# Edge records scattered from 128 partitions with a last column of 34, in a two-layer graph network

**Trace summary.** The page is one execution under the profiler, slowest core; times in us unless marked ns, Lnnn a source line. Parts: engine busy times, 40 slices in busy tenths (PEclk is TensorE's granted clock), DMA queues, the critical chain, the costliest instruction groups (busy, mean ns, idle before and its releaser), DMA issues. The chain is left out here.

```text
span 3184.1 us, 41658 instructions
## 1 busy us (share of the span) xinstructions
PE 2723.6 (86%) x12633; PEld 1448.9 (46%) x12633; DVE 1879.3 (59%) x3044; ACT 1431.0 (45%) x3459; POOL 1605.9 (50%) x1477
## 2 busy tenths in 40 slices
PE   1579999299999999999999978889995999899956
PEld 0443333144444444444444447533332438687733
DVE  6522234388888888888888867534445410555522
ACT  0102221287787787787777751023332102155410
POOL 5768788566767776767777611257771000000023
PEclk9689999599999999999999988999997999899968
DMA  3341112477777777777777733098895100000345
GB/s 90 87 121 23 31 23 53 157 251 235 244 247 244 242 245 248 235 248 245 240 244 251 234 103 141 1 354 324 316 328 154 59 2 1 3 1 0 116 147 174
DMA packets 195864, 514.33 MB, mean 162 GB/s; under 512 B 53575, under 2 KB 71477, under 8 KB 195769
## 3 DMA queue, kind: packets, MB, share of 16 engines
q0 software_dynamic: 116432, 334.82, 33.5%
q1 hardware_dynamic: 79337, 178.29, 16.3%
HBM read 544.20 MB, written 46.96 MB: 186 GB/s over the span
## 5 line engine op out<-in xcount | busy, mean ns | idle before, releaser
L810 POOL DMA_INDIRECT edge_at_d<-table_d,edge_ids x360 | 475.6, 1321 | 166.6 <-issue 91.6
L818 POOL DMA_INDIRECT edge_at_s<-table_s,edge_ids x360 | 368.3, 1023 | 205.9 <-ACT edge_scaled L989 105.6
L674 POOL DMA_INDIRECT records<-records_rec,records_slot x330 | 404.4, 1225 | 107.0 <-issue 97.2
L989 ACT ACTIVATE edge_scaled<-edge_at_s,edge_rec 128x256 f32<-128x256 f32 x1080 | 449.3, 501 | 0.0
L901 PE MATMUL edge_sums<-edge_msg,edge_spread 128*125 128x512 f32 x720 | 385.3, 617 | 15.6 <-DVE edge_msg L1115 6.8
L2632 POOL MEMSET switch_none<- 16x128 f32 x1 | 0.2, 194 | 630.5 <-POOLq L1573 630.5
L902 PE MATMUL edge_sums<-edge_scaled,edge_spread 128*125 128x384 f32 x720 | 292.4, 488 | 0.0
L1083 DVE TENSOR_TENSOR edge_ww<-edge_wb,edge_wa_sb 128x1024 f32<-128x1024 f32 x180 | 219.8, 1221 | 24.4 <-ACT edge_wa_sb L976 17.8
L902 PEld LDWEIGHTS edge_sums<-edge_scaled,edge_spread 128*125 128x125 f32 x720 | 135.7, 189 | 175.1 <-issue 175.1
L838 PE MATMUL edge_turn<-k_ident,edge_at_s 128*128 128x128 f32 x1080 | 140.1, 281 | 85.5 <-DVE edge_at_s L1060 84.2
L1060 DVE TENSOR_TENSOR edge_at_s<-edge_at_s,edge_at_d 128x1536 f32<-128x1536 f32 x90 | 158.3, 1759 | 93.0 <-DMA edge_at_s<-table_s,edge_ids 92.5
(11 more groups left out here) (429 smaller groups left out, 5471.6 us busy)
## 6 DMA issues: line engine op xcount, KB each, us to landing
experts_mat<-in_L_ffn_w_dram SPq DMA_DIRECT2D x54, 1024.0 KB, 8.4
ffn_mat<-in_L_ffn_w_dram SPq DMA_DIRECT2D x42, 1024.0 KB, 8.7
sw_switch<-in_L_ffn_expert_w_dram SPq DMA_DIRECT2D x16, 1024.0 KB, 7.9
edge_rec<-records SPq DMA_DIRECT2D x90, 80.0 KB
records_rec<-in_edges_dram POOLq DMA_DIRECT2D x10, 644.5 KB, 5.5
edge_at_d<-table_d,edge_ids POOLq DMA_INDIRECT x360
edge_at_s<-table_s,edge_ids POOLq DMA_INDIRECT x360
records<-records_rec,records_slot POOLq DMA_INDIRECT x330, 2.8
```

The costliest lines, as they stand in the source:

```text
L674: pool.indirect_dma_start(out=self.records, out_offset=bass.IndirectOffsetOnAxis(ap=self.slot[:, n:n + 1], axis=0), in_=self.rec[:, b, f, ...
L810: pool.indirect_dma_start(out=at_d[:, rd, j, :], out_offset=None, in_=table_d, in_offset=bass.IndirectOffsetOnAxis(ap=ids[:, rr, j, 0:1], ...
L818: pool.indirect_dma_start(out=at_s[:, rs, j, :], out_offset=None, in_=table_s, in_offset=bass.IndirectOffsetOnAxis(ap=ids[:, rr, j, 1:2], ...
L989: done = act.activation(scaled[:, c % 2, j, m, :, :], units[:, 1 + m:5:3 - m, :], ACT.Copy, scale=rec[:, c % RINGR, j, 33 + m:34 + m])
```

**Old kernel.**

- time, median of 3 (lowest, highest): 3199.89 us (3199.2, 3203.4)
- the profiled execution: time, span: 3185.9 us, 3184.1 us
- granted TensorE clock, mean: 0.941
- busy of the span: TensorE, VectorE, ScalarE, GpSimd: 86%, 59%, 45%, 50%
- 6 scatters of the placing stage; next stage starts: 36.7 to 45.3 us; 47.6 us
- edge ends arrive, VectorE reads them: issued 3.9 us, read at 9.0 us
- 330 scatters, first start to last start: 36.7 to 567.3 us
- last stores of the node tables issued; mixer starts: 184.1 us; 184.6 us
- a scatter, from issue to landing, median: 2.8 us

**Task.**

```python
edge_index = jnp.stack([src, dst])                       # 41250 edges
xn = _layernorm(x, axis=-1)
x = x + _L0_gnn_ref(xn, edge_attr_4, edge_attr_32, edge_index, ...) + _L0_mix_ref(xn[None], ...)[0]
x = x + _L0_ffn_ref(_layernorm(x, axis=-1)[None], ...)[0]
xn = _layernorm(x, axis=-1)
x = x + _L1_gnn_ref(xn, edge_index, ...) + _L1_mix_ref(xn[None], ...)[0]
x = x + _L1_ffn_ref(_layernorm(x, axis=-1)[None], ...)[0]

def _L0_gnn_ref(x, edge_sh, edge_attr, edge_index, ...):
    edge_dst, edge_src = (edge_index[0], edge_index[1])
    ...
    edge_feat = merge_irreps(out0, out1)
    out = jax.ops.segment_sum(edge_feat, edge_dst, num_segments=old_x.shape[0])
```

**Change tried.** The edges are laid on 128 partitions, 322 to a partition, and the 34 that are left over form a column 323 on 34 partitions. The other 94 places of that column get the node number N, whose block lies beyond the ten; their row becomes about 2^20, and the scatter has a bounds check that leaves such rows out. So there are 323 scatters of up to 128 records, nine loads of the buffers bring 33 columns and the last brings 25 and the rest, and the mixer has 243 of them. The two lists of ends come in four transfers in place of two, of which the last two wait for VectorE to fill the last column.

```diff
--- before.py
+++ after.py
@@ -382,10 +382,12 @@
 
 GROUP = 512
 GTILES = GROUP // 128
-EF = E // P
+EF, REST = E // 128, E % 128
+COLS = EF + 1
 GROUPS = (E + TILES * (GROUP - 1)) // GROUP
 REC = 40
-ECH, ECHUNKS = 33, EF // 33
+ECH = 33
+ECHUNKS = (COLS + ECH - 1) // ECH
 AHEAD_FROM = 8
 FILL = 32
 LAST = TILES - 1
@@ -399,17 +401,18 @@
 
     with ExitStack() as ctx:
         s = Shop(nc, ctx, "places")
-        ids = s.sb("ids", [P, 2, EF], I32)
-        d = s.sb("d", [P, EF])
-        block_i = s.sb("block_i", [P, 2, EF], I32)
-        block_n = s.sb("block_n", [P, EF])
-        ones = s.sb("ones", [P, EF])
-        inside = s.sb("inside", [P, TILES, EF])
-        rank = s.sb("rank", [P, TILES, EF])
-        totals = s.sb("totals", [P, TILES])
+        ids = s.sb("ids", [128, 2, COLS], I32)
+        d = s.sb("d", [128, COLS])
+        block_i = s.sb("block_i", [128, 2, COLS], I32)
+        block_n = s.sb("block_n", [128, COLS])
+        ones = s.sb("ones", [128, COLS])
+        inside = s.sb("inside", [128, TILES, COLS])
+        rank = s.sb("rank", [128, TILES, COLS])
+        totals = s.sb("totals", [128, TILES])
+        beyond = s.sb("beyond", [128, 1])
         small = s.sb("small", [128, 6, TILES])
         whole = s.sb("whole", [128, 2, TILES], I32)
-        place = s.sb("place", [P, EF])
+        place = s.sb("place", [128, COLS])
         pad = s.sb("pad", [128, FILL, REC])
         fill_rows = s.sb("fill_rows", [128, 2], I32)
         block_f = s.sb("block_f", [1, GROUPS])
@@ -418,13 +421,16 @@
         fill_f = s.sb("fill_f", [128, 5])
         sums = s.ps("sums", [128, 2, 512])
         fields, slot = scatter.fields, scatter.slot
-        loaded, masked, counted, summed, chain, listed, done, told = (
-            s.sem(n) for n in ("loaded", "masked", "counted", "summed", "chain", "listed", "done", "told"))
+        loaded, cornered, masked, counted, summed, chain, listed, done, told = (
+            s.sem(n) for n in ("loaded", "cornered", "masked", "counted", "summed", "chain", "listed", "done", "told"))
         with nc.Block() as block:
             @block.sync
             def _(sp):
-                sp.dma_start(ids[:, 0, :], src.rearrange("(p f) -> p f", f=EF)).then_inc(loaded, 16)
-                sp.dma_start(ids[:, 1, :], dst.rearrange("(p f) -> p f", f=EF)).then_inc(loaded, 16)
+                sp.dma_start(ids[:, 0, 0:EF], src[0:128 * EF].rearrange("(p f) -> p f", f=EF)).then_inc(loaded, 16)
+                sp.dma_start(ids[:, 1, 0:EF], dst[0:128 * EF].rearrange("(p f) -> p f", f=EF)).then_inc(loaded, 16)
+                sp.wait_ge(cornered, 1)
+                for q, ends in enumerate((src, dst)):
+                    sp.dma_start(ids[0:REST, q, EF:COLS], ends[128 * EF:E].rearrange("(p f) -> p f", f=1)).then_inc(loaded, 16)
                 for t in range(0, TILES, 2):
                     for part in PARTS:
                         sp.dma_start(x[part, t:t + 2, :], tiles_of(x_dram)[part, t:t + 2, :]).then_inc(arriving[t // 2], 16)
@@ -448,8 +454,8 @@
             @block.tensor
             def _(pe):
                 pe.wait_ge(counted, 1)
-                pe.matmul(sums[0:P, 0, 0:TILES], k.before[0:P, 0:P], totals[:, :], start=True, stop=True)
-                pe.matmul(sums[:, 1, 0:TILES], k.ones[0:P, :], totals[:, :], start=True, stop=True).then_inc(summed, 1)
+                pe.matmul(sums[:, 0, 0:TILES], k.before[:, :], totals[:, :], start=True, stop=True)
+                pe.matmul(sums[:, 1, 0:TILES], k.ones[:, :], totals[:, :], start=True, stop=True).then_inc(summed, 1)
 
             @block.vector
             def _(dve):
@@ -462,6 +468,8 @@
                     ins.then_inc(chain, 1)
                     dve.wait_ge(chain, n)
 
+
+                dve.memset(ids[:, :, EF], N).then_inc(cornered, 1)
                 dve.memset(ones[:, :], 1.0)
                 dve.memset(fields[:, :, 3], 0.0)
 
@@ -470,7 +478,7 @@
                 link(dve.tensor_reduce(fill_f[:, 0:1], picked[:, :], AX.X, ALU.add))
                 link(dve.scalar_tensor_tensor(fill_f[:, 0:1], fill_f[:, 0:1], -16.0, k.part_f[:, :], ALU.mult, ALU.add))
 
-                dve.wait_ge(loaded, 32)
+                dve.wait_ge(loaded, 64)
                 link(dve.tensor_copy(d[:, :], ids[:, 0, :]))
 
                 link(dve.tensor_scalar(block_i[:, 0, :], d[:, :], 1049.0, None, ALU.mult))
@@ -482,10 +490,11 @@
                 for b in range(TILES):
                     last = dve.tensor_tensor_scan(rank[:, b, :], ones[:, :], inside[:, b, :], 0.0, ALU.mult, ALU.add)
                 link(last)
-                dve.tensor_copy(totals[:, :], rank[:, :, EF - 1]).then_inc(counted, 1)
+                dve.tensor_copy(totals[:, :], rank[:, :, COLS - 1]).then_inc(counted, 1)
                 dve.tensor_copy(fields[:, :, 0], d[:, :])
                 dve.tensor_copy(fields[:, :, 1], ids[:, 1, :])
                 link(dve.scalar_tensor_tensor(fields[:, :, 2], block_n[:, :], -float(P), d[:, :], ALU.mult, ALU.add))
+                link(dve.tensor_scalar(beyond[:, :], block_n[:, EF:COLS], float(TILES), 2.0 ** 20, ALU.is_ge, ALU.mult))
                 dve.wait_ge(summed, 1)
 
                 link(dve.tensor_scalar(whole[:, 0, :], sums[:, 1, 0:TILES], float(GROUP - 1), None, ALU.add))
@@ -504,13 +513,14 @@
                 dve.tensor_copy(fill_rows[:, :], fill_f[:, 1:3]).then_inc(listed, 1)
 
                 link(dve.tensor_tensor(small[:, 2, :], small[:, 1, :], small[:, 0, :], ALU.subtract))
-                link(dve.scalar_tensor_tensor(small[0:P, 3, :], small[0:P, 2, :], float(GROUP), sums[0:P, 0, 0:TILES],
+                link(dve.scalar_tensor_tensor(small[:, 3, :], small[:, 2, :], float(GROUP), sums[:, 0, 0:TILES],
                                               ALU.mult, ALU.add))
                 for b in range(TILES):
-                    last = dve.scalar_tensor_tensor(inside[:, b, :], rank[:, b, :], small[0:P, 3, b:b + 1], inside[:, b, :],
+                    last = dve.scalar_tensor_tensor(inside[:, b, :], rank[:, b, :], small[:, 3, b:b + 1], inside[:, b, :],
                                                     ALU.add, ALU.mult)
                 link(last)
                 link(dve.tensor_reduce(place[:, :], inside.rearrange("p b f -> p f b"), AX.X, ALU.add))
+                link(dve.tensor_tensor(place[:, EF:COLS], place[:, EF:COLS], beyond[:, :], ALU.add))
                 dve.tensor_scalar(slot[:, :], place[:, :], -1.0, None, ALU.add).then_inc(done, 1)
 
                 dve.tensor_copy(k.groups_of[:, 0:TILES - 1], small[:, 0, 0:TILES - 1])
@@ -623,15 +633,16 @@
 
 
     def __init__(self, s, w, records):
-        self.rec = s.sb("rec", [P, 2, ECH, REC])
-        self.fields = s.sb("fields", [P, EF, 4])
-        self.slot = s.sb("slot", [P, EF], I32)
+        self.rec = s.sb("rec", [128, 2, ECH, REC])
+        self.fields = s.sb("fields", [128, COLS, 4])
+        self.slot = s.sb("slot", [128, COLS], I32)
         self.pad_set, self.padded, self.merged = s.sem("pad_set"), s.sem("padded"), s.sem("merged")
         self.edges_in = [s.sem(f"edges_in{b}") for b in range(2)]
         self.scattered = [s.sem(f"scattered{b}") for b in range(2)]
         self.records = records
         self.pieces = records.rearrange("(p f) c -> p (f c)", f=FILL)
-        self.source = w["edges"].rearrange("(p f) c -> p f c", f=EF)
+        self.source = w["edges"][0:128 * EF, :].rearrange("(p f) c -> p f c", f=EF)
+        self.rest = w["edges"][128 * EF:E, :].rearrange("(p f) c -> p f c", f=1)
 
     def start(self, pool, pad):
 
@@ -659,7 +670,10 @@
         b = c % 2
         if c >= 2:
             pool.wait_ge(self.scattered[b], 16 * ECH * (c // 2))
-        pool.dma_start(self.rec[:, b, :, :], self.source[:, c * ECH:(c + 1) * ECH]).then_inc(self.edges_in[b], 16)
+        count = min(ECH, EF - c * ECH)
+        pool.dma_start(self.rec[:, b, 0:count, :], self.source[:, c * ECH:c * ECH + count]).then_inc(self.edges_in[b], 16)
+        if count < ECH:
+            pool.dma_start(self.rec[0:REST, b, count:count + 1, :], self.rest).then_inc(self.edges_in[b], 16)
 
     def run(self, pool, first, last):
         for n in range(first, last):
@@ -668,16 +682,18 @@
             if f == AHEAD_FROM and c + 1 < ECHUNKS:
                 self.load(pool, c + 1)
             if f == 0:
-                pool.wait_ge(self.edges_in[b], 16 * (c // 2 + 1))
-                pool.tensor_copy(self.rec[:, b, :, 36:40], self.fields[:, c * ECH:(c + 1) * ECH, :]).then_inc(self.merged, 1)
+                count = min(ECH, COLS - c * ECH)
+                pool.wait_ge(self.edges_in[b], 16 * (c // 2 + 1 + (c == ECHUNKS - 1)))
+                pool.tensor_copy(self.rec[:, b, 0:count, 36:40], self.fields[:, c * ECH:c * ECH + count, :]
+                                 ).then_inc(self.merged, 1)
                 pool.wait_ge(self.merged, c + 1)
             pool.indirect_dma_start(out=self.records, out_offset=bass.IndirectOffsetOnAxis(
```

(11 more changed lines are left out.)

**Outcome.** Change in run time: -0.89%.

| | before | after |
|---|---|---|
| time, median of 4 (lowest, highest), us | 3199.55 (3195.88, 3203.4) | 3171.61 (3166.75, 3174.61) |
| ratio, 95% interval | | 0.9911 (0.9894 to 0.9928) |
| the profiled execution: time, span, us | 3185.9, 3184.1 | 3172.2, 3170.5 |

The kernel is 28 us faster, by the interval 23 to 34. The forecast was 3182 us in a range of 3177 to 3192: the side was right, the gain was forecast too small.

What follows compares the result with a forecast made beforehand. GpSimd's scatter chain was taken to bound the first normalization and the mixer. Mixer 14, first normalization 4.3 and first six scatters 1.1, less 1 for placing, gave 18 us, so 3182 us; range 3177 to 3192.

Steps and rivals of the forecast that it cites:

- What bounds the kernel here: GpSimd's scatter chain ends the first normalization and the mixer; the node tables end with their stores.
- A shorter scatter: Each scatter about 0.18 us shorter at 128 partitions: 4.3 us in the first normalization, 1.1 from the first six.
- The mixer: The scatter chain drops behind the mixer's own work; the stage ends with its last store, about 559.5 against 573.5: 14 us.
- The placing stage: Two small transfers and two small VectorE operations added, 2% of columns taken away: about 1 us lost.
- The node tables: This stage ends with its stores and gives nothing.
- The sum: Whole kernel: 14 + 4.3 + 1.1 - 1 = 18 us gained, so 3182 us.
- The way to the other side, a dearer bounds check: The check lengthens every scatter of 160-byte rows by 0.15 us, giving 3231 us; slower had chance 0.04.

**Why the forecast had the side right and the size too small.**

The main cause is the number of partitions that a scatter names. A scatter of 125 partitions keeps GpSimd 1187 ns, one of 128 keeps it 972 (medians). With 330 scatters of 128 in the old layout, three of the partitions dead, the kernel took 3172.1 us against 3196.4, a ratio of 0.9926 (0.991 to 0.9943) where the change has 0.9911 (0.9894 to 0.9928). The new layout, with 323 scatters in place of 330, adds nothing that can be told from noise: with dead partitions the edge stage starts at 547.3 us, with the new layout at 548.1, before at 573.5.

- **What bounds the kernel here: right.** The forecast took GpSimd's chain of scatters as the last of the first normalization and of the mixer, and not of the node tables. In the trace of before both stages end behind the last scatter, and after the change VectorE's wait at the end of the mixer fell from 18.8 to 3.9 us.
- **A shorter scatter: right, a little small.** It read 0.18 us from two other scatters of the same trace, 1198 ns at 125 partitions and 1010 at 128, although their rows carry other sizes. Measured is 0.215 us on the median. The first normalization, with 24 scatters, was forecast to give 24 x 0.18 = 4.3 us and became 5.9 us shorter. Here 24 x 0.215 is 5.2; most of the rest is a stretch in which VectorE works beside the scatters, where three took 1.43 us each before and 1.04 to 1.06 after.
- **The mixer: right.** The gain was to stop at the mixer's own last store, at 14 us, and 15.1 came. The last of the 243 shorter scatters is done at 499 us, the last store is issued by 545 and the edge stage starts at 548.
- **The placing stage: its cost was set too high.** The two added transfers and two added VectorE operations were to cost 1 us against 1.1 gained by six shorter scatters, so 0.1 in all; the stage became 0.7 us shorter.
- **The node tables: the step that failed.** The forecast said that they end with their stores and so give nothing. They do end with their stores, but the stores are held up by the scatters that run beside them. The stage became 3.7 us shorter. The stores' starts stretch over 28.5 us before and 25.4 after, 41.2 us with scatters of 127 partitions, and 23.9 us with the scatters taken out of the stage. VectorE's work for the tables is no rival: it ended 76.7 us after the stage began before the change, 76.0 after it and 76.4 with the scatters taken out. That stores and scatters meet at the DMA engines is a likely reading, but no trace here shows where they meet. A stage that GpSimd does not end can still be sped up by it.
- **The sum.** 14 + 4.3 + 1.1 - 1 = 18.4 us was forecast; 15.1 + 5.9 + 3.7 + 0.7 = 25.4 us stand at the start of the edge stage. The timed medians differ by 28 us, in an interval of 23 to 34, so nothing beyond the 25.4 needs a cause. The mis-sized terms are the node tables (nothing forecast, 3.7 measured), then 1.6 us in the first normalization, 1.1 in the mixer and 0.6 in the placing stage: 7 us short in all, more than half of it the node tables.
- **The way to the other side, a dearer bounds check, is real but small.** With the check alone the kernel was slower by 0.25% (0.11 to 0.39%), and the edge stage started 5.3 us later. The bad case had set 150 ns on every scatter. The median scatter did not change at all; instead the first scatter behind a copy that GpSimd makes into a buffer of records started 0.92 us after the copy where it had been 0.30, and the seven such places in the mixer make 4.3 us of the 5.5 that its scatters lost.

Why 128 is shorter: a scatter of 127 partitions takes 2547 ns and lands after 5.8 us, one of 126 takes 996 ns, so it is not the count of rows. The Trainium skill, page "DMA: Bandwidth & Descriptors", section "Why a DMA increments its semaphore by 16 and not by 1", says that a transfer is dealt to the largest number of DMA engines, at most 16, that divides the outer dimension of both its sides; that makes 16 for 128, 14 for 126, 5 for 125 and 1 for 127. By that rule the four durations order with the rows that the fullest engine gets (8, 9, 25, 127), at 12.5 to 13.3 ns a row across the wide steps. The traces agree in duration, and in landing where they tell it (2.2 us at 128 after the change, 2.8 at 125, 5.8 at 127); the engines themselves were not counted, so the rule is the best account here and not shown.

**What to carry to other kernels.**

Give a scatter like this one, of 160-byte rows, 128 partitions, even when a few rows are dead and a bounds check must leave them out: at 125 each of 330 scatters cost 0.2 us more, at 127 each cost 1.6 us more and the kernel lost 600 us. Look for the cost of the new form in the same trace, at another instruction that already has it, and then ask at each stage two questions: does this chain end it, and does what ends it issue transfers while the chain runs? Counting instructions saved was the wrong measure here: seven scatters fewer gave nothing that can be seen.

**What the runs showed of the hardware.**

- The time in which GpSimd issues a scatter does not follow its number of rows: 1187 ns at 125 partitions, 996 at 126, 2547 at 127, 974 at 128.
- A bounds check left the median scatter at 1187 ns. The scatter behind a copy of GpSimd's started 0.92 us after the copy with the check and 0.30 us without it, at nine of the ten copies (0.96 and 0.54 us at the first).
- Scatters of 160-byte rows delay stores that another queue issues: table stores whose starts stretch over 23.9 us alone took 24.3 us beside scatters of 126 partitions, 25.4 and 25.8 beside 128, 28.5 and 29.4 beside 125, and 41.2 beside 127.
- After the edge stage starts, single executions of nearly the same program differ by 12 us, so one profile's span does not size a change of 25 us: here the two spans differ by 13.6 us where the timed medians differ by 28.
